# Spreading the experts' token weights by DMA from memory in place of a product on TensorE

## The chip, the cores and the metric

The kernel runs on one core of one Trainium2 chip. The metric is the device time of one execution in microseconds. TensorE is named PE in the rows, VectorE DVE, ScalarE ACT, GpSimd POOL and SyncE SP.

## The reference

Four layers follow each other on a residual stream `x` of 4096 tokens with 128 channels (8 sequences of 512). Each layer adds an attention or state-space block and a feed-forward block, both fed with the normalized stream. All numbers are float32. The change touches the feed-forward block of the layer with index 2, a mixture of 64 experts:

```python
logits = x @ gate_w.T                       # n tokens, E = 64 experts
scores = sigmoid(logits)
...                                         # 4 of 8 groups, then the best K = 8 experts of a token
topk_w = topk_w / (topk_w.sum(-1) + 1e-20) * 2.5
...                                         # an expert takes its first CAP = 128 tokens
g = einsum('ech,ehi->eci', buf, w_gate)     # H = 128, I = 64
u = einsum('ech,ehi->eci', buf, w_up)
y = einsum('eci,eih->ech', silu(g) * u, w_down)
out = zeros.at[token].add(y_slots * w_slot)
```

## The kernel before

`layer2` normalizes `x`, turns it to channels on partitions (`xnT`, 128 x 4096), runs the attention and then `l2_moe`. The layers are separated by barriers of all engines, and so are the parts of `l2_moe`.

The first part of `l2_moe` is the routing. It ends with `CT` (64 x 4096): for each expert (partition) and token (column) the weight with which the expert's result counts, zero where the token doesn't go there (L1842). The weights of the experts, `wg`, `wu` and `wd`, are loaded meanwhile (`sp_load`, L1731 to L1734).

The second part computes all experts for all tokens, in 256 steps. A step is a pair of experts `p` (32 of them, 2 x 64 = 128 channels) for a sequence `b` of 512 tokens. Two slots work in turn, slot 0 on the even sequences and slot 1 on the odd ones, each with four of the eight PSUM banks. `order` is written out by `rounds`: pair of slot 0, pair of slot 1, scale of slot 0, scale of slot 1, and so on; every engine follows that order.

- TensorE (`pe`), for a pair: it waits until the slot's pair before has been scaled, multiplies `wg` and `wu` with `xnT` into two banks, and then `pick` with `CT` into the third. `pick` (64 x 32 x 128) is made by one copy of VectorE at L1852: for pair `p` it has a one in the row of each of the two experts and in that expert's 64 columns, so that the product has on each of the 128 channels the weight of that channel's expert. This third product signals `pair_mm`. Behind it stands `down` for the slot's pair before: four products of `h` with `wd`, accumulated in the fourth bank over the 32 pairs.
- ScalarE (`act`) waits for `pair_mm` and writes `g`, the Silu of the first bank (L1906).
- VectorE (`dve`) multiplies `g` with the second bank into `h` (L1916), and `h` with the third bank (L1918), which signals `scaled`.
- After 32 pairs the sum of the fourth bank is added to `x` (L1921), and the slot goes on with the sequence after the next.

All products are called from helpers, `mm` at L108 and `tr` at L113. A float32 matmul stands in the trace as two passes, so `wd,h` counts eight in a step and the others two. SP has no work in the second part.

Of the kernel before, what the change touches and what calls it, by code (L numbers as in the profile page):

```python
# [7 lines left out]
F32 = mybir.dt.float32  # L8
# [3 lines left out]
ALU = mybir.AluOpType  # L12
AX = mybir.AxisListType

P = 128
NB, SEQ = 8, 512
NT = NB * SEQ
# [17 lines left out]
class Core:  # L35
# [31 lines left out]
    def sb(self, ctx, name, shape, dt=F32):  # L67
        n = self.used[name] = self.used.get(name, 0) + 1
        return ctx.enter_context(self.nc.sbuf_tensor(f"{name}_{n}", shape, dt))
# [17 lines left out]
def ordinals(order):  # L87

    seen, nth = {}, {}
    for name, item in order:  # L90
        seen[name] = nth[name, item] = seen.get(name, 0) + 1
    return nth
# [14 lines left out]
def mm(c, out, lhsT, rhs, start=True, stop=True):  # L107
    return c.pe.matmul(out, lhsT, rhs, start=start, stop=stop, skip_group_check=True)  # L108
# [145 lines left out]
def x_of(x, b):  # L254
    return x[:, TPS * b:TPS * (b + 1), :].rearrange("p a d -> p (a d)")
# [1457 lines left out]
def l2_moe(c, ins, x, xnT):  # L1713
    E, K, G, TG, CAP, SCALE = 64, 8, 8, 4, 128, 2.5
    EG, I = E // G, 64
    with ExitStack() as ctx:
        sb = lambda name, shape, dt=F32: c.sb(ctx, name, shape, dt)
# [4 lines left out]
        CT = sb("CT", [E, NT])  # L1722
# [124 lines left out]
            dve_route(c.dve)  # L1847
            c.barrier()

        pick = sb("pick", [E, E // 2, 2 * I])  # L1850
        slots = [dict(bank=4 * s, g=[sb("g", [P, SEQ]) for _ in range(2)], h=[sb("h", [P, SEQ]) for _ in range(2)]) for s in range(2)]
        c.dve.tensor_copy(pick[:, :, :].rearrange("p a (b i) -> p (a b) i", i=I), c.ident[0:E, 0:E].unsqueeze(2).to_broadcast([E, E, I]))  # L1852
        c.pe.wait_ge(loaded, 64)
        c.barrier()

# [13 lines left out]
        order = [s for r in rounds([list(steps(s)) for s in range(2)], (0, 0)) for s in r]  # L1869
        nth = ordinals(order)  # L1870
        pair_mm, gated, scaled, all_down, added = (c.sem("l2f_" + n) for n in ("pair_mm", "gated", "scaled", "all_down", "added"))

        def pe(e):
            def down(b, p):
                sl = slots[b % 2]
                e.wait_ge(scaled, nth["scale", (b, p)])
                for t in range(TPS):
                    i = mm(c, c.ps[:, sl["bank"] + 3, t * P:(t + 1) * P], sl["h"][p % 2][:, t * P:(t + 1) * P], wd[:, p, :], False, p == LAST)
                return i

            for name, it in order:
                if name == "pair":
                    b, p = it
                    bk = slots[b % 2]["bank"]
                    xs = xnT[:, b * SEQ:(b + 1) * SEQ]
                    if p:
                        e.wait_ge(scaled, nth["scale", (b, p - 1)])
                    else:
                        if b >= 2:
                            e.wait_ge(added, nth["end", b - 2])  # L1890
                        mm(c, c.ps[:, bk + 3, :], zeros[:, :], zeros[:, 0:P].unsqueeze(1).to_broadcast([P, 4, P]), True, False)
                    for j, wt in enumerate((wg, wu)):
                        mm(c, c.ps[:, bk + j, :], wt[:, 2 * p:2 * p + 2, :].rearrange("p a i -> p (a i)"), xs)
                    mm(c, c.ps[:, bk + 2, :], pick[:, p, :], CT[:, b * SEQ:(b + 1) * SEQ]).then_inc(pair_mm)
                    if p:
                        down(b, p - 1)
                elif name == "end":
                    down(it, LAST).then_inc(all_down)

        def act(e):  # L1900
            for name, it in order:
                if name == "pair":
                    b, p = it
                    sl = slots[b % 2]
                    e.wait_ge(pair_mm, nth["pair", it])
                    e.activation(sl["g"][p % 2][:, :], c.ps[:, sl["bank"], :], ACT.Silu).then_inc(gated)  # L1906

        def dve(e):
            for name, it in order:
                if name == "scale":  # L1910
                    b, p = it
                    sl = slots[b % 2]
                    bk, g, h = sl["bank"], sl["g"][p % 2], sl["h"][p % 2]

                    e.wait_ge(gated, nth["pair", it])
                    e.tensor_tensor(h[:, :], g[:, :], c.ps[:, bk + 1, :], ALU.mult).then_inc(own.up())  # L1916
                    e.wait_ge(own.sem, own.n)
                    e.tensor_tensor(h[:, :], h[:, :], c.ps[:, bk + 2, :], ALU.mult).then_inc(scaled)  # L1918
                elif name == "end":
                    e.wait_ge(all_down, nth["end", it])  # L1920
                    e.tensor_tensor(x_of(x, it), x_of(x, it), c.ps[:, slots[it % 2]["bank"] + 3, :], ALU.add).then_inc(added)  # L1921

        pe(c.pe)
        act(c.act)
        dve(c.dve)
        c.barrier()

# [9 lines left out]
def layer2(c, ins, x):  # L1937
    with ExitStack() as ctx:
        xnT = c.sb(ctx, "xnT", [P, NT])
        normal_by_channel(c, x, xnT)  # L1940
        with ExitStack() as actx:
            wo = output_weights(c, actx, ins)
            l2_attention(c, ins, x, xnT, wo)
        l2_moe(c, ins, x, xnT)
# [398 lines left out]
```

## Time and profile before

| | us |
|---|---|
| Median of 3 runs (11199.04 to 11212.17) | 11209.55 |
| The profiled execution's own time | 11207.88 |
| Its span | 11206.6 |
| The loop over the pairs, first product to last addition | 9479.8 to 10478.9 |
| TensorE busy in the whole span | 9283.9 |

The span begins with the profile's first instruction, and all places in time are counted from there. Busy shares over the span are averages over four layers; the change is in one stage of about 1000 us of it. Records of matmuls overlap a little, since they are pipelined, so that distances between starts are a better measure than lengths.

### The profile page before, as it was taken

What the parts mean: (1) busy time and instruction counts of PE and PEld (TensorE: products, weight loads), DVE (VectorE), ACT (ScalarE), POOL (GpSimd) and SP (SyncE); (2) the same over time, 40 slices, a digit from 0 to 9 for tenths busy, and PEclk for the clock granted to TensorE, in tenths of its full rate; (3) what the DMA queues carried; (4) which work ended last, traced back from release to release, by engine and by line L of the source; (5) the groups of instructions that cost most, each with busy time, mean ns of one, the idle gap of its engine ahead of it and who ended that gap; (6) DMA issues with size and microseconds to landing.
All of it is one profiled execution on the core that took longest, in us unless ns stands there. A gap on an engine that the chain in (4) does not pass through costs nothing. (4 is left out here: it accounts for less than half of the span.)

```text
span 11206.6 us, 230654 instructions
## 1 busy us (share of the span) xinstructions
PE 9283.9 (83%) x100567; PEld 6535.0 (58%) x100567; DVE 8443.4 (75%) x11447; ACT 4719.4 (42%) x8947; POOL 3874.1 (35%) x1555
## 2 busy tenths in 40 slices
PE   5664788799999999999995888888888886999746
PEld 3442223466666666666663777777777775444315
DVE  4558688777878878888784999999999997333352
ACT  4431322455555555555553444444444442111211
POOL 0000000222222222222231888888888883000000
PEclk8775877899999999999997999999999998999867
DMA  0000000111111111111110000000000001000000
GB/s 9 1 3 0 4 0 0 40 28 36 26 27 37 26 39 27 37 26 28 25 26 20 1 1 1 1 1 1 1 1 1 1 1 23 1 0 1 4 2 8
DMA packets 124289, 144.49 MB, mean 13 GB/s; under 512 B 49659, under 2 KB 73609, under 8 KB 122508
## 3 DMA queue, kind: packets, MB, share of 16 engines
q1 hardware_dynamic: 123276, 129.72, 4.7%
q8 instruction: 790, 12.94, 0.5%
q14 instruction: 223, 1.83, 0.1%
HBM read 33.13 MB, written 2.10 MB: 3 GB/s over the span
## 5 line engine op out<-in xcount | busy, mean ns | idle before, releaser
L1634 POOL TENSOR_TENSOR E<-K,X 128x2048 f32<-128x2048 f32 (+9 forms) x768 | 2722.5, 3574 | 668.1 <-DVE EV L1667 345.8
L1323 POOL TENSOR_TENSOR B<-raw,rot 128x512 f32<-128x512 f32 x768 | 1147.4, 1517 | 2812.6 <-DVE raw L1361 2812.6
L1618 ACT ACTIVATE E<-E 128x512 f32<-128x512 f32 (+63 forms) x4096 | 1355.0, 407 | 1682.4 <-DVE E L1658 1682.4
L1557 PE MATMUL ps<-ident,E 128*128 128x128 f32 (+15 forms) x10240 | 1377.2, 290 | 448.4 <-ACT E L1618 447.0
L1557 PEld LDWEIGHTS ps<-ident,E 128*128 128x128 f32 (+15 forms) x10240 | 1183.3, 138 | 551.0 <-ACT E L1618 508.7
L1658 DVE TENSOR_TENSOR E<-E,ps 128x2048 f32<-128x2048 f32 (+9 forms) x768 | 1316.6, 1714 | 6.5 <-POOL E L1634 6.5
L1667 DVE TENSOR_TENSOR EV<-E,ps 128x2048 f32<-128x2048 f32 (+9 forms) x768 | 1306.5, 1701 | 0.0
L1557 PE MATMUL ps<-ident,EV 128*128 128x128 f32 (+15 forms) x10240 | 1292.6, 279 | 0.0
L1557 PEld LDWEIGHTS ps<-ident,EV 128*128 128x128 f32 (+15 forms) x10240 | 1148.9, 134 | 31.5
L108 PE MATMUL ps<-qkv,xsT 128*128 128x512 f32 (+1 forms) x3072 | 1113.5, 605 | 54.2 <-ACT kT L1287 42.0
L113 PE MATMUL ps<-ident,E 128*128 128x128 f32 x4352 | 637.2, 297 | 246.9 <-DVE E L424 198.6
L113 PEld LDWEIGHTS ps<-ident,E 128*128 128x128 f32 x4352 | 542.3, 153 | 359.7 <-DVE E L424 223.2
L1161 PE MATMUL ps<-ident,A 128*128 128x128 f32 x3072 | 715.1, 279 | 27.1 <-issue 15.0
L1161 PE MATMUL ps<-ident,B 128*128 128x128 f32 x3072 | 709.5, 277 | 2.0 <-issue 1.9
L1916 DVE TENSOR_TENSOR h<-g,ps 128x512 f32<-128x512 f32 x256 | 176.0, 687 | 619.9 <-ACT g L1906 619.9
L108 PEld LDWEIGHTS ps<-qkv,xsT 128*128 128x128 f32 (+1 forms) x3072 | 361.6, 165 | 405.7 <-issue 326.0
L1361 DVE TENSOR_TENSOR raw<-raw,inv 128x1024 f32<-128x1024 f32 x384 | 557.9, 1453 | 17.9 <-DVE inv L878 0.4
L1367 DVE TENSOR_TENSOR A<-raw,rot 128x1024 f32<-128x1024 f32 x384 | 570.4, 1486 | 1.0
L1276 ACT ACTIVATE B<-ps 128x1024 f32<-128x1024 f32 x384 | 392.4, 1022 | 387.0 <-PE ps L108 385.7
L1161 PEld LDWEIGHTS ps<-ident,A 128*128 128x128 f32 x3072 | 440.1, 143 | 119.1 <-issue 104.2
L1906 ACT ACTIVATE g<-ps 128x512 f32<-128x512 f32 x256 | 152.9, 597 | 836.5 <-PE ps L108 836.5
L1350 DVE TENSOR_REDUCE ss<-B 128x16 f32<-128x1024 f32 x384 | 451.3, 1197 | 63.2 <-ACT B L1276 63.2
(392 smaller groups left out, 15385.3 us busy)
## 6 DMA issues: line engine op xcount, KB each, us to landing
V<-V SPq DMA_DIRECT2D x1440, 64.0 KB, 2.1
qkv<-in_L_ffn_Wqkv SPq DMA_DIRECT2D x6, 1536.0 KB
wo<-in_L_ffn_Wo SPq DMA_DIRECT2D x6, 512.0 KB
rot<-in_rotary SPq DMA_DIRECT2D x24, 128.0 KB
wo<-in_L_attn_Wo SPq DMA_DIRECT2D x128, 4.0 KB
wd<-in_L_ffn_w_down SPq DMA_DIRECT2D x2, 1024.0 KB, 16.0
out<-x SPq DMA_DIRECT2D x1, 2048.0 KB
w<-in_L_ffn_W SPq DMA_DIRECT2D x6, 341.0 KB
```

The lines of the kernel that those rows point to most:

```text
L108: return c.pe.matmul(out, lhsT, rhs, start=start, stop=stop, skip_group_check=True)
L113: return c.pe.transpose(out, in_, c.ident[0:k, 0:k])
L1161: i = e.matmul(c.ps[:, bk + h // 4, (h % 4) * P:(h % 4 + 1) * P], sl[term][:, j, 2 * h:2 * h + 2, :].rearrange("p a d -> p (a d)"), c.iden ...
L1323: i_ = e.tensor_tensor(sl["B"][:, j, :, o:o + 32], sl["raw"][:, j, :, i:i + 32], w["rot"][:, 2 + j, t, o:o + 32].unsqueeze(1).to_broadcast ...
L1350: e.tensor_reduce(ss[:, j, :], B[:, j, :, :], AX.X, ALU.add).then_inc(own.up())
L1361: e.tensor_tensor(raw[:, j, :, :], raw[:, j, :, :], inv[:, j, :].unsqueeze(2).to_broadcast([P, HEADS, HD]), ALU.mult).then_inc(unit)
L1367: e.tensor_tensor(A[:, j, :, :], raw[:, j, :, :], w["rot"][:, j, t, :].unsqueeze(1).to_broadcast([P, HEADS, HD]), ALU.mult).then_inc(cosines)
L1557: i = c.pe.matmul(c.ps[0:r, sl["bank"] + bank, q:q + P], by_key(buf, nk, n)[:, k, q:q + r], c.ident[:, :], start=k0 + k == 0 and q == 0, s ...
L1618: i = e.activation(E[:, k, 0:seen(k0 + k)], E[:, k, 0:seen(k0 + k)], ACT.Exp)
L1634: e.tensor_tensor(E, keys.unsqueeze(2).to_broadcast(shape), bound.unsqueeze(1).to_broadcast(shape), ALU.subtract).then_inc(differences)
L1658: e.tensor_tensor(E, E, c.ps[:, sl["bank"] + Q_BANK, 0:n].unsqueeze(1).to_broadcast([P, nk, n]), ALU.mult).then_inc(scaled)
L1667: e.tensor_tensor(by_query(Vs[it % VB], nk, n), by_query(Es[it % EB], nk, n), values.unsqueeze(2).to_broadcast([P, nk, n // HH, HH]), ALU. ...
```

## The change

The third product and `pick` are taken out. `CT` is written to memory once, as `rows` (64 x 4096), after the routing's barrier. From there SP reads, for each sequence and each quad (four pairs, that is eight experts), the quad's weights into a tile `spread` (128 x 4 x 512): one DMA for the 64 partitions of the even experts, one for the 64 of the odd ones. Each DMA reads four rows of 512 numbers, 64 times over, with a zero step in its outermost dimension. A slot has two such tiles; a tile is refilled once the last pair of the quad before the last has been scaled. VectorE's second product takes its factor from `spread` in place of the third bank, after a wait for the tile's transfers, and the product of `wu` now signals `pair_mm`.

```diff
-        pick = sb("pick", [E, E // 2, 2 * I])
+
+        QUAD, QUADS = 4, E // 2 // 4
+        spread = [[sb("spread", [P, QUAD, SEQ]) for _ in range(2)] for _ in range(2)]
...
-        c.dve.tensor_copy(pick[:, :, :].rearrange("p a (b i) -> p (a b) i", i=I), c.ident[0:E, 0:E].unsqueeze(2).to_broadcast([E, E, I]))
+        rows, rows_there = c.nc.dram_tensor("l2f_rows", [E, NT], F32).ap(), c.sem("l2f_rows")
+        c.sp.dma_start(rows, CT[:, :]).then_inc(rows_there, 16)
...
+        spread_there = [[c.sem(f"l2f_spread{s}{k}") for k in range(2)] for s in range(2)]
+
+        def sp(e):
+            e.wait_ge(rows_there, 16)
+            by_half = rows.rearrange("(p a) n -> a p n", a=2)
+            for n in range(NB // 2 * QUADS):
+                for s in range(2):
+                    b, q = s + 2 * (n // QUADS), n % QUADS
+                    if n >= 2:
+
+                        e.wait_ge(scaled, nth["scale", (s + 2 * ((n - 2) // QUADS), (n - 2) % QUADS * QUAD + QUAD - 1)])
+                    for a in range(2):
+                        src = by_half[a:a + 1, q * QUAD:(q + 1) * QUAD, b * SEQ:(b + 1) * SEQ].to_broadcast([I, QUAD, SEQ])
+                        e.dma_start(spread[s][n % 2][a * I:(a + 1) * I, :, :], src).then_inc(spread_there[s][n % 2], 16)
...
-                        mm(c, c.ps[:, bk + j, :], wt[:, 2 * p:2 * p + 2, :].rearrange("p a i -> p (a i)"), xs)
-                    mm(c, c.ps[:, bk + 2, :], pick[:, p, :], CT[:, b * SEQ:(b + 1) * SEQ]).then_inc(pair_mm)
+                        i = mm(c, c.ps[:, bk + j, :], wt[:, 2 * p:2 * p + 2, :].rearrange("p a i -> p (a i)"), xs)
+                    i.then_inc(pair_mm)
...
-                    e.tensor_tensor(h[:, :], h[:, :], c.ps[:, bk + 2, :], ALU.mult).then_inc(scaled)
+                    n = b // 2 * QUADS + p // QUAD
+                    e.wait_ge(spread_there[b % 2][n % 2], 32 * (n // 2 + 1))
+                    e.tensor_tensor(h[:, :], h[:, :], spread[b % 2][n % 2][:, p % QUAD, :], ALU.mult).then_inc(scaled)
```

## Rows read from the trace of the kernel before

**Rows 1.** The page's first part: busy us, share of the span, instructions.

```profile
PE 9283.9 (83%) x100567; PEld 6535.0 (58%) x100567; DVE 8443.4 (75%) x11447; ACT 4719.4 (42%) x8947; POOL 3874.1 (35%) x1555
```

**Rows 2.** Busy us of each engine in stretches of the stage, clock, DMA share, GB/s.

```profile
9480.00:9490.00 10.00, 9.55 (x18) 3.17 (x17) 2.74 (x4) 2.48 (x3) 0.00 (x0) 0.83 0.00 1
...
9740.00:9985.00 245.00, 243.44 (x890) 118.27 (x889) 87.59 (x128) 37.62 (x63) 0.00 (x0) 1.00 0.00 1
```

**Rows 3.** Timeline, TensorE's products of one step: start, us, instructions.

```profile
9569.43 1.02 PE L108 MATMUL ps<-xnT,wg 128*128 128x512 f32 x2
9570.29 1.02 PE L108 MATMUL ps<-xnT,wu 128*128 128x512 f32 x2
9571.24 1.12 PE L108 MATMUL ps<-CT,pick 64*128 64x512 f32 x2
9572.29 1.16 PE L108 MATMUL ps<-wd,h 128*128 128x128 f32 x8
9573.29 1.02 PE L108 MATMUL ps<-xnT,wg 128*128 128x512 f32 x2
```

**Rows 4.** Groups of instructions, 9440 to 10520: busy us, mean ns, idle before, releaser.

```profile
L108 PE MATMUL ps<-CT,pick 64*128 64x512 f32 x512 | 287.3, 641 | 0.0
L108 PE MATMUL ps<-xnT,wg 128*128 128x512 f32 x512 | 263.4, 596 | 0.4 <-DVE h L1918 0.4
...
L1918 DVE TENSOR_TENSOR h<-h,ps 128x512 f32<-128x512 f32 x256 | 175.8, 687 | 8.8
```

**Rows 5.** Timeline, TensorE's weight loads in the step of rows 3.

```profile
9571.24 0.29 PEld L108 LDWEIGHTS ps<-CT,pick 64*128 64x128 f32 x2 [0.76 <-issue]
9572.29 0.97 PEld L108 LDWEIGHTS ps<-wd,h 128*128 128x128 f32 x8 [0.76 <-issue]
```

**Rows 6.** Timeline, last layer's feed-forward block: products, first load behind; two windows' ends.

```profile
11087.09 2.74 PE L108 MATMUL ps<-xnT,w 128*128 128x512 f32 x6
...
11089.24 0.19 PEld L108 LDWEIGHTS ps<-w,a 128*128 128x128 f32 x1 [0.24 <-issue]
11089.67 0.61 PE L108 MATMUL ps<-w,a 128*128 128x128 f32 x4
...
11089.67 1.05 PE L108 MATMUL ps<-w,a 128*128 128x128 f32 x8
```

**Rows 7.** Timeline, ScalarE and VectorE in a step.

```profile
9902.84 0.60 ACT L1906 ACTIVATE g<-ps 128x512 f32<-128x512 f32 x1 [3.26 <-PE ps L108]
...
9904.19 0.69 DVE L1918 TENSOR_TENSOR h<-h,ps 128x512 f32<-128x512 f32 x1
```

**Rows 8.** SP's issue of `taps`, and stretches behind it, columns as rows 2.

```profile
10507.29 0.43 SPq L1964 DMA_DIRECT2D taps<-in_L_attn_conv_w  x1
...
10508.50:10509.50 1.00, 0.00 (x0) 0.00 (x0) 0.00 (x0) 0.00 (x0) 0.00 (x0) 1.00 0.99 395
10509.50:10510.50 1.00, 0.00 (x0) 0.00 (x0) 0.00 (x0) 0.00 (x0) 0.00 (x0) 1.00 0.88 297
```

**Rows 9.** The stretch in which the loads of `wd` end, columns as rows 2.

```profile
9404.00:9416.00 12.00, 0.00 (x0) 0.00 (x0) 11.76 (x14) 0.00 (x0) 0.00 (x0) 0.50 1.08 169
```

**Rows 10.** TensorE beside a load of weights in another layer: stretch, product.

```profile
4088.00:4096.00 8.00, 7.14 (x166) 5.42 (x166) 5.20 (x6) 3.39 (x5) 0.90 (x1) 1.00 0.82 268
...
L108 PE MATMUL ps<-qkv,xsT x4: 592/592/595, 4089.2 to 4090.4; 128*128 128x512 f32 x4
```

**Rows 11.** The output's transfer: a stretch of it, and SP's wait for it.

```profile
11199.00:11203.00 4.00, 0.00 (x0) 0.00 (x0) 0.00 (x0) 0.00 (x0) 0.00 (x0) 0.66 1.03 291
...
SPq L2325 <- DMA out<-x: 8.3, 1, 8.3
```

**Rows 12.** Timeline, the start of the stage.

```profile
9477.44 2.29 DVE L1852 COPY pick<-ident 64x4096 f32<-64x4096 f32 x1
...
9489.21 0.69 DVE L1918 TENSOR_TENSOR h<-h,ps 128x512 f32<-128x512 f32 x1
...
9492.23 1.02 PE L108 MATMUL ps<-xnT,wg 128*128 128x512 f32 x2
```

More of the change, by code:

```diff
@@ L1921, in dve @@
                     e.tensor_tensor(x_of(x, it), x_of(x, it), c.ps[:, slots[it % 2]["bank"] + 3, :], ALU.add).then_inc(added)
+        sp(c.sp)
         pe(c.pe)
```

## The prediction

> **What bounds the kernel now.** I read the page's engine shares first, then the stage that the diff touches by stretches, its groups of instructions, one step of it in order of time, and last the transfers elsewhere in the kernel that resemble the new ones. TensorE is the busiest engine of the whole kernel [rows 1], but a share over 11 ms says nothing of one stage. Inside the loop over the experts, from 9490 us on, TensorE is busy 243 of 245 us at a granted clock of 1.00, VectorE 88 us and ScalarE 38 us; the DMA engines have a share of 0.00 [rows 2]. So this loop is as long as TensorE's work in it, and nothing else is near.
>
> One step (one pair of experts for one sequence, 256 of them) repeats every 3.86 us: the gate product at 9569.43, up at 9570.29, `pick` at 9571.24, down at 9572.29, the next gate product at 9573.29 [rows 3]. The gaps are 0.86, 0.95, 1.05 and 1.00 us. The stage's group of `pick` products, 512 records at 641 ns [rows 4], overstates them, since neighbours overlap: I go by the starts.
>
> **Removed: the `pick` product.** Its own gap is 1.05 us. There is more, and it is seen in the weight loads. The loads of `pick` and of the first down product begin only when their matmuls begin, after 0.76 us without one [rows 5]. Between products with 128 rows the load comes a pass early: in the last layer six passes of a 128x512 product take from 11087.09 to 11089.67, 0.43 us each up to the start of the 128-column products behind them, whose first load stands at 11089.24, a pass ahead [rows 6]. `pick` has 64 rows, and each change of form costs: up lasts 0.95 instead of 2 x 0.43 = 0.86 (0.09 lost), and the down products take 1.00 where eight passes spaced as those in the last layer, (1.05 - 0.61) / 4 = 0.11 from the rows of eight and of four of them, take 0.89 (0.11 lost). With `pick` gone, up and down have one form and stand as in [rows 6]. New step: 0.86 + 0.86 + 0.89 = 2.61 us, a gain of 1.25 a step, of which 1.05 is certain if TensorE still bounds, and 0.20 rests on the analogy.
>
> Does it still bound? VectorE does two products of 687 ns a step (the second is shown [rows 4], the first has the same mean), 1.4 of 2.61 us; ScalarE 0.60. The second product now reads two tiles in SBUF in place of one in PSUM; I keep 0.69. Its added wait for `spread_there` queues behind it only VectorE's next products. A sequence's own chain from the end of up: 0.17 until the matmul's end, 0.63 for ScalarE with its hand-over and twice 0.72 for VectorE (its second product starts 1.35 behind ScalarE's start, and lasts 0.69 [rows 7]), about 2.3 us with the hand-over to TensorE. TensorE meanwhile does down of this sequence, gate and up of the other, and its down: 0.89 + 1.72 + 0.89 = 3.5 us. Cover remains, 1.2 us. If it were gone, each microsecond of chain over 3.5 would cost one per two steps.
>
> **Added: the transfers.** 64 groups (8 sequences x 8 quads) of two DMAs of 0.52 MB, 67 MB in all, on SP's queue, which has nothing else to do in this stage. A buffer is freed when its quad's last pair is scaled, and the next use of it is one quad later: 4 pairs x 2 sequences x 2.61 = 20.9 us for both sequences' 2.1 MB. So 10.4 us for 1.05 MB, 100 GB/s, is the need. No row shows this transfer. Fast bound: `taps` is also a broadcast of one row of memory to all partitions, outermost step zero, 0.5 MB; the two microseconds in which it must pass (it is issued at 10507.29 behind a 0.25 MB load) show 395 and 297 GB/s, mean 346 [rows 8]. At that rate a group takes 3.0 us. Slow bound: the two 1 MB loads of `wd`, each into 64 partitions as here, but in 512-byte runs, are the last of their queue and fill 9404 to 9416 at 169 GB/s [rows 9]: 6.2 us. Both are under 10.4, so all groups after the first are hidden. If this cover is gone, the step is a quarter of a group's time. SP's issues, 0.43 us each [rows 8], 128 of them, delay nobody.
>
> The slower load [rows 9] is the one into 64 partitions, and the fast one [rows 8] goes to 128. The Trainium skill ("SBUF — State Buffer", section "Door 1: The DMA port swizzle") says that 64 partitions reach only 8 of 16 ports, with 196 GB/s measured at 1 MiB, and that two transfers to the two halves serialize. By that rule, which speaks against the fast bound, a group would take 5.4 us, still hidden, and the second sequence's group would land 4.8 us later than at the rate of [rows 8]; the trace's slow load, at 169 GB/s, is on the rule's side.
>
> Do the transfers slow the engines? At 268 GB/s, TensorE's 128x512 products last 592 to 595 ns [rows 10], as in this stage (wg 596 [rows 4]). I take nothing.
>
> **The start.** `CT` is done just before the copy that makes `pick` starts at 9477.44; this copy (2.3 us) goes [rows 12], so TensorE starts at about 9477.5 instead of 9479.8. But the weights must go to memory and come back first. `rows` is 1.05 MB from 64 partitions. `out` (2.1 MB) moved at 291 GB/s, 7.2 us, and was awaited 8.3 us after its issue of 0.4 us [rows 11]: 1.5 us stand around a transfer. `rows` then takes 1.5 + 3.6 = 5.1 us (at 291) or 7.7 us (at 169). The first group takes 4.5 or 7.7 us, the other sequence's lands 3.0 or 6.2 us later. From 9477.5 that is 9490.1 or 9499.1 us for the second sequence, whose second product on VectorE stood at 9489.21; the second sequence's second gate product, at 9492.23 before, follows at 9490.8 or 9499.8, that is -1.4 or +7.6 us. Middle +3. TensorE idles some microseconds here; the granted clock was 0.83 in the ten microseconds from 9480 before [rows 2], and a pause brings the half rate back for about a step: +2, from 0 to 3. I take +5 (from -1.4 to +10.6).
>
> **Unchanged:** the eight sequence ends with their waits for the addition, and everything outside the stage.
>
> **The sum**, against the profiled execution (span 11206.6, time 11207.9; the median of the runs shown, 11209.55, is 0.015% from it): 253 steps lie behind that second gate product. 253 x 1.245 (3.86 - 2.615, two passes at 0.86, 0.86 and eight at 0.112) = 315. 11207.9 - 315 + 5 = 10898 us.
>
> **Rivals.**
> *A. The loss at the change from up to down stays.* Up and down are parted by a wait on `scaled`; if the down products' load is not pulled ahead, 0.20 of each step stays: 253 x 1.05 = 266, 10947 us. For it: the 0.76 us gaps of [rows 5]. Against: in [rows 6] such a wait lies between too, and the load is early. Chance 0.08.
> *B. The DMA is the bound, yet the kernel is faster.* Half the rate of [rows 9], 85 GB/s, makes 12.4 us a group, 64 x 12.4 = 794 us for the 986 us from 9492 to 10478: 11207.9 - 192 + 8 = 11024 us. For it: all engines read the same 2 KB at once. Against: `taps` did that at 346 GB/s. Chance 0.07.
> *C. Slower: the copies don't spread over the DMA engines*, because the source's outer step is zero. Place: each group; price at one engine's share, 346 / 16 = 22 GB/s: 48 us a group, 64 x 48 = 3070 us where 986 were, 13300 us. It decides from 986 / 64 = 15.4 us a group on, 68 GB/s. Against: `taps` again, whose outer step is zero too. Chance 0.05.
> *D. A sequence's chain binds:* the second product slowed by the DMA's writes. At 1.2 us more than 0.69 it begins to cost; at 2 us more, 0.4 us a step, 10999 us. No row speaks for it. Chance 0.03.
> The forecast has 0.77.
>
> **How the numbers follow.** The forecast's own range: the start gives -6.4 to +5.6, the step's 0.01 us of reading 253 x 0.01 = 2.5: 10889 to 10906; the 1.7 us between the profiled execution and the median widen it to 10887 and 10908. With A above it, which takes it to 10950, 0.85 is held, and B is left out. Chances: about 0.2% is what a measurement of this kernel can tell from no change. Faster by more: the forecast, A, B but for a little, and D, 0.93. Within it: B at about 68 GB/s, 0.02. Slower: 0.05.
>
> **What would show it.** In the changed kernel's stage: gate starts every 2.61 us; no load gap of 0.76 ahead of down; two matmul records fewer in each step; VectorE waiting for ScalarE, not for `spread`, except once at the start, there 1 to 9 us; DMA at about 100 GB/s through the stage, in bursts with pauses between them; the stage from 9477.5 to about 10168. Wrong would be: a DMA share near 1 all through (B or C), a step of 2.81 (A), TensorE waiting for VectorE each step (D).

## The result

The changed kernel takes 10895.33 us, the median of 4 runs (10885.53 to 10901.75), where the kernel before takes 11210.86 us (11199.04 to 11226.41) beside it. The ratio is 0.9714, 95% interval 0.9699 to 0.973: 2.9% faster. The profiled execution took 10901.75 us, its span is 10900.5.

The page's first part of the changed kernel (busy us, share of the span, instructions) answers to [rows 1]; the stretches (us, busy of PE, PEld, DVE, ACT and POOL, clock, DMA share, GB/s) to [rows 2]; the groups to [rows 4].

```profile
PE 8973.2 (82%) x100055; PEld 6482.0 (59%) x100055; DVE 8434.8 (77%) x11446; ACT 4719.9 (43%) x8947; POOL 3877.3 (36%) x1555
```

```profile
9480.00:9490.00 10.00, 5.62 (x9) 1.94 (x7) 0.69 (x1) 2.48 (x3) 0.00 (x0) 0.67 0.59 132
9490.00:9500.00 10.00, 4.49 (x12) 2.37 (x12) 1.29 (x2) 0.60 (x1) 0.00 (x0) 0.59 0.92 200
...
9740.00:9985.00 245.00, 243.27 (x1119) 154.04 (x1118) 129.44 (x188) 55.52 (x93) 0.00 (x0) 1.00 0.46 100
```

```profile
L108 PE MATMUL ps<-xnT,wg 128*128 128x512 f32 x512 | 264.9, 599 | 10.8 <-DVE h L1938 10.8
...
L1938 DVE TENSOR_TENSOR h<-h,spread 128x512 f32<-128x512 f32 x256 | 177.1, 692 | 22.2 <-DMA spread<-l2f_rows 13.4
L1934 DVE TENSOR_TENSOR h<-g,ps 128x512 f32<-128x512 f32 x256 | 175.9, 687 | 303.9 <-ACT g L1924 303.9
```

TensorE is as full as before, 243 of 245 us, and VectorE has 129 us of work in the stretch instead of 88: its instructions for a pair are the same two, and more pairs fall into the stretch. The DMA engines now move 100 GB/s. The only waits for a transfer are two, 13.4 us in all, and the 10.8 us in which TensorE waits for VectorE hang on them.

One step in order of time, products and then weight loads, answers to [rows 3] and [rows 5]:

```profile
9568.86 1.02 PE L108 MATMUL ps<-xnT,wg 128*128 128x512 f32 x2
9569.72 1.02 PE L108 MATMUL ps<-xnT,wu 128*128 128x512 f32 x2
9570.58 1.05 PE L108 MATMUL ps<-wd,h 128*128 128x128 f32 x8
9571.47 1.02 PE L108 MATMUL ps<-xnT,wg 128*128 128x512 f32 x2
```

```profile
9570.15 0.19 PEld L108 LDWEIGHTS ps<-wd,h 128*128 128x128 f32 x1 [0.24 <-issue]
9570.58 0.86 PEld L108 LDWEIGHTS ps<-wd,h 128*128 128x128 f32 x7 [0.24 <-issue]
```

The gaps are 0.86, 0.86 and 0.89, 2.61 us in all. The first load for down stands a pass (0.43 us) ahead of its product, where it began with it before.

The start, all engines in order of time, answers to [rows 12] (SPq is SP's queue):

```profile
9474.03 4.42 DVE L1842 SCALAR_TENSOR_TENSOR CT<-mT,wT 64x4096 f32<-64x4096 f32 x1
9478.52 0.53 SPq L1855 DMA_DIRECT2D l2f_rows<-CT  x1
...
9485.36 9.36 SPq L1889 DMA_DIRECT2D spread<-l2f_rows  x8
...
9494.20 0.69 DVE L1938 TENSOR_TENSOR h<-h,spread 128x512 f32<-128x512 f32 x1 [8.75 <-DMA spread<-l2f_rows]
...
9494.95 2.08 PE L108 MATMUL ps<-xnT,wg 128*128 128x512 f32 x2 [9.33 <-DVE h L1938]
...
9500.15 0.69 DVE L1938 TENSOR_TENSOR h<-h,spread 128x512 f32<-128x512 f32 x1 [4.66 <-DMA spread<-l2f_rows]
...
9500.90 1.12 PE L108 MATMUL ps<-xnT,wg 128*128 128x512 f32 x2 [1.47 <-DVE h L1938]
```

`CT` ends 1.15 us later here than before (9478.45 against 9477.30), so I count from there. The write has landed 6.9 us after `CT`'s end, the first group 15.7 us, the second sequence's 21.7. The second sequence's second gate product, 9500.90, stands 22.45 us after `CT`'s end; it stood 14.93 us after it before. The gate products of the first sequence's second pair take 2.08 us for two passes in place of 1.02, the half rate (the granted clock is 0.59 in the stretch from 9490 to 9500, in which TensorE first stood idle for 9.33 us). It costs nothing there: the next thing that TensorE needs is the second sequence's scaling, which waits for its transfer until 9500.15, and from 9500.90 on the products have the full rate again.

So the profiled stage, from `CT`'s end to the end of the last addition, goes from 1001.6 to 693.7 us: 7.5 us lost at the start, 315.4 us gained behind it (986.7 to 671.2). The rest of the span is 1.8 us longer.

### The profile page after: what moved, and what is told of

It reads as the page before. It is cut to its first block and busy times, and to the rows that moved or that the text cites. A ratio compares the mean times of both kernels' runs of the same rounds, so it can differ in the third digit from the quotient of the medians.

```text
span 10900.5 us, 230014 instructions
## 1 busy us (share of the span) xinstructions
PE 8973.2 (82%) x100055; PEld 6482.0 (59%) x100055; DVE 8434.8 (77%) x11446; ACT 4719.9 (43%) x8947; POOL 3877.3 (36%) x1555
## 5 line engine op out<-in xcount | busy, mean ns | idle before, releaser
L1161 PEld LDWEIGHTS ps<-ident,B 128*128 128x128 f32 x3072 | 442.1, 144 | 55.4 <-issue 55.1
L1293 ACT ACTIVATE V<-ps 128x1024 f32<-128x1024 f32 x192 | 196.7, 1025 | 576.2 <-PE ps L108 366.9
```

The lines of the kernel that those rows point to most:

```text
L1161: i = e.matmul(c.ps[:, bk + h // 4, (h % 4) * P:(h % 4 + 1) * P], sl[term][:, j, 2 * h:2 * h + 2, :].rearrange("p a d -> p (a d)"), c.iden ...
```

## The experiments

Two lengths are used throughout, both read from such rows as above: the *start*, from `CT`'s end to the fourth gate product (the second sequence's second pair), and the *loop*, from there to the end of the last addition in the stage. Total times of single runs of one kernel differ by up to 37 us, so effects of some microseconds are read in these two lengths.

**The changed kernel once more, no edit.**

> The changed kernel once more, beside the three below on one chip, so that differences of some microseconds can be read. Every theory: ratio to the kernel before 0.9714 as measured; step 2.61 us, one long wait at the start.

Measured: 10895.88 us, ratio 0.9731 (0.9718 to 0.9744) to 11202.09. Start 22.13, loop 671.24 us. It repeats, the loop to the hundredth.

**The product out, nothing in its place.**

```diff
-                    mm(c, c.ps[:, bk + 2, :], pick[:, p, :], CT[:, b * SEQ:(b + 1) * SEQ]).then_inc(pair_mm)
+                    i.then_inc(pair_mm)
```

> The kernel before with the product of pick and CT and the making of pick left out and nothing in their place (VectorE multiplies with what the third bank happens to hold, so the experts' token weights are left out). My theory (the gain is TensorE's alone, the transfers cost only at the start): step 2.61 us, and the second sequence's second gate product stands about 4.5 us after the stage's first product instead of 22 us in the changed kernel and 12.4 us in the kernel before; 255 x 1.25 = 319 us and 2.3 us of the copy, so about 321 us under the kernel before, and about 10 us under the changed kernel. Rival (the transfers slow the engines in the loop): step under 2.61 here, by more than 10 us under the changed kernel in all. Rival (VectorE's reading of SBUF instead of PSUM is what gained): step above 2.61.

Measured: 10874.86 us, ratio 0.9712 (0.9699 to 0.9725). The gate products at the start, and the last addition:

```profile
9460.14 1.91 PE L108 MATMUL ps<-xnT,wg 128*128 128x512 f32 x2
9463.31 1.02 PE L108 MATMUL ps<-xnT,wg 128*128 128x512 f32 x2
9466.80 1.12 PE L108 MATMUL ps<-xnT,wg 128*128 128x512 f32 x2 [1.61 <-DVE h L1916]
9469.51 1.02 PE L108 MATMUL ps<-xnT,wg 128*128 128x512 f32 x2
...
10139.95 0.69 DVE L1919 TENSOR_TENSOR x<-x,ps 128x512 f32<-128x512 f32 x1 [0.65 <-PE ps L108]
```

The loop is 10140.64 - 9469.51 = 671.13 us, against 671.24 with all transfers, and VectorE's second product, which still reads PSUM here, lasts 686 ns against 692. So the transfers and SBUF in place of PSUM together move the loop by 0.1 us: its gain is TensorE's alone. The start is 9.98 us. My 4.5 us from the stage's first product to the fourth gate product was wrong (it is 9.8, from the product of `zeros` at 9459.74, from which the 22 and 12.4 us are counted too): I had left out that each slot's second pair waits for its first scaling in every version. The stage, 681.1 us, is 320.5 under the kernel before (321 expected) and 12.3 under the changed kernel run beside it (about 10).

**Transfers only at the start.**

```diff
-            for n in range(NB // 2 * QUADS):
+            for n in range(2):
```

> The changed kernel with only the first two quads of each slot loaded (the later ones multiply with these again, so later experts' and sequences' weights are left out). The start is as in the changed kernel, the loop has no transfer from about 9520 us on. My theory: no difference in time, within 1 us in the loop's length (step 2.61, VectorE's second product 692 ns or 687). Rival (contention): each step shorter by what the transfers cost, 0.02 us a step would be 5 us.

Measured: 10886.73 us, ratio 0.9722 (0.9709 to 0.9736). Start 22.13, loop 671.25. The same stretch in the changed kernel, without later transfers, and without any (run before this one):

```profile
9530.00:10100.00 570.00, 564.81 (x2590) 357.20 (x2589) 301.08 (x438) 128.36 (x215) 0.00 (x0) 1.00 0.47 100
```

```profile
9530.00:10100.00 570.00, 564.80 (x2595) 357.43 (x2594) 301.04 (x438) 128.75 (x216) 0.00 (x0) 1.00 0.00 1
```

```profile
9530.00:10100.00 570.00, 564.81 (x2591) 357.17 (x2590) 299.87 (x438) 128.41 (x215) 0.00 (x0) 1.00 0.00 1
```

100 GB/s or none, TensorE is busy for the same 564.8 us. The Trainium skill ("SBUF — State Buffer", section "SBUF: two separate sides") says that engines and DMA reach SBUF by separate ports and don't contend; these rows agree.

**A pick of 128 rows**, in the kernel before: does the change of form cost?

```diff
-        pick = sb("pick", [E, E // 2, 2 * I])
+        pick = sb("pick", [P, E // 2, 2 * I])
+        c.dve.memset(CT[E:P, :], 0.0)
+        c.dve.memset(pick[E:P, :, :], 0.0)
```

> The kernel before with pick and CT on 128 partitions, the lower 64 zero: the same product with 128 rows, so that no product of the loop differs in form. My theory (0.39 us of a step are lost at the two changes of form: 0.09 ahead of pick, 0.19 in and behind it, 0.11 in down): step 3 x 0.86 + 0.89 = 3.47 us, 255 x 0.39 = 99 us under the kernel before, some 2 us of it given back for the zeros. Rival (the early load is missing for another reason, the wait or the semaphore): step 3.86, same time as before.

Measured: 11104.51 us, ratio 0.9924 (0.9909 to 0.9939). Products of a step, and a load:

```profile
9602.24 1.02 PE L108 MATMUL ps<-xnT,wg 128*128 128x512 f32 x2
9603.10 1.02 PE L108 MATMUL ps<-xnT,wu 128*128 128x512 f32 x2
9603.96 1.02 PE L108 MATMUL ps<-CT,pick 128*128 128x512 f32 x2
9604.82 1.05 PE L108 MATMUL ps<-wd,h 128*128 128x128 f32 x8
9605.71 1.02 PE L108 MATMUL ps<-xnT,wg 128*128 128x512 f32 x2
```

```profile
9603.53 0.19 PEld L108 LDWEIGHTS ps<-CT,pick 128*128 128x128 f32 x1 [0.24 <-issue]
```

The step is 3.47 us instead of 3.86 with every product kept, and the load of `pick` now stands a pass ahead. 0.39 us of a step were lost to the form alone; the loop is 98.4 us shorter. The start is 9 us longer than before (23.95 against 14.93): the two zero fills take VectorE 3.47 us each and stand behind 1.0 and 0.8 us of idle time, where I had allowed 2 us for all of it. Twice as many rows in the array, half of them zeros, made the kernel 0.8% faster. So the diff's 1.25 us a step are 0.86 for the product as such and 0.39 for its form. It is the change between 128 and 64 rows that goes with a late load, and not the 64 rows as such: the two loads of `pick`, 184 ns each, stand together in 0.29 us at the start of its first pass [rows 5], so the second of them is early, and late are only the first of `pick` and the first of down.

**A shorter start.** The first eight experts' rows of two sequences (32 KB) are written first, the first pairs have transfers of their own, and most of `CT` is written behind them:

```diff
-        c.sp.dma_start(rows, CT[:, :]).then_inc(rows_there, 16)
+        c.sp.dma_start(rows[0:2 * QUAD, 0:2 * SEQ], CT[0:2 * QUAD, 0:2 * SEQ]).then_inc(head_there, 16)
+        c.sp.dma_start(rows[0:2 * QUAD, 2 * SEQ:], CT[0:2 * QUAD, 2 * SEQ:]).then_inc(rows_there, 16)
...
+            e.wait_ge(head_there, 16)
+            for part, there in ((slice(0, 1), first_there), (slice(1, QUAD), [spread_there[s][0] for s in range(2)])):
+                for s in range(2):
+                    for a in range(2):
+                        src = by_half[a:a + 1, part, s * SEQ:(s + 1) * SEQ].to_broadcast([I, part.stop - part.start, SEQ])
+                        e.dma_start(spread[s][0][a * I:(a + 1) * I, part, :], src).then_inc(there[s], 16)
+            e.dma_start(rows[2 * QUAD:, :], CT[2 * QUAD:, :]).then_inc(rows_there, 16)
```

> The changed kernel with a shorter start: the first 8 experts' rows of the first two sequences (32 KB) are written first and on their own, the first pair of each slot has transfers of its own (2 x 128 KB), then the rest of the first quads, and only then the rest of CT is written. My theory (the start's wait is the 1 MB write and the 1 MB group ahead of the first pair): first wait of VectorE for spread under 3 us instead of 8.8, the second gone or under 1 us, no cold clock after it; 8 to 12 us under the changed kernel. Rival (the wait is fixed latency of two transfers in a row): under 3 us gained.

Measured: 10886.89 us, ratio 0.9716 (0.9701 to 0.9732), where the changed kernel beside it has 0.9731. VectorE's products with `spread` at the start:

```profile
9473.92 0.69 DVE L1950 TENSOR_TENSOR h<-h,spread 128x512 f32<-128x512 f32 x1
...
9479.23 0.69 DVE L1950 TENSOR_TENSOR h<-h,spread 128x512 f32<-128x512 f32 x1 [1.23 <-DMA spread<-l2f_rows]
...
9483.83 0.69 DVE L1950 TENSOR_TENSOR h<-h,spread 128x512 f32<-128x512 f32 x1 [3.21 <-DMA spread<-l2f_rows]
```

Both long waits are gone and the start is 9.98 us, as without any transfer. Three shorter ones stand behind it, which I had not expected, the two shown and one of 2.0 us at 9500.39, 6.5 us in all, and the loop is 674.1, 3.0 us more than without any transfer. Start and loop together are 9.3 us shorter than in the changed kernel beside it. So the wait was mostly the bytes ahead of the first pair; by fixed latency alone under 3 us would have been gained.

**Twice the transfers.**

```diff
-                        e.dma_start(spread[s][n % 2][a * I:(a + 1) * I, :, :], src).then_inc(spread_there[s][n % 2], 16)
+                        for tile in [spread[s][n % 2]] + extra[s][n % 2]:
+                            e.dma_start(tile[a * I:(a + 1) * I, :, :], src).then_inc(spread_there[s][n % 2], 16)
```

> The changed kernel with every transfer of a quad made twice, the second into a tile that nobody reads: 200 GB/s are needed at a step of 2.61. The bursts of the changed kernel ran at 205 to 230 GB/s. My theory (each DMA goes to 64 partitions and moves about 215 GB/s, the cover is 10.4 us for a group): the transfers just fit, step 2.61 to 2.65, DMA share near 1; the start longer by about 10 us. Rival (they slow each other, or the rate under load is lower, 170 GB/s): step 2 x 1.05 / 0.17 / 4 = 3.1 us, 120 us longer.

**2.75 times the transfers** (the same edit with a second extra tile, of three pairs).

> As e5_twice, with a third copy of three pairs of the four: 2.75 times the bytes. My theory: the transfers are the bound, 2.88 MB in a quad at 215 GB/s, 13.4 us, step 3.35 us: about 190 us over the changed kernel plus 17 us of start, still some 100 us under the kernel before. Rival (the rate is that of 128 partitions, 346 GB/s and more, since the two halves run at once): step stays 2.61.

Measured: 10910.12 us, ratio 0.9749 (0.9735 to 0.9764) for twice, and 11116.91 us, ratio 0.9935 (0.992 to 0.995) for 2.75 times. The same stretch of both:

```profile
9530.00:10100.00 570.00, 564.20 (x2590) 356.95 (x2589) 300.05 (x437) 128.59 (x216) 0.00 (x0) 1.00 1.02 198
```

```profile
9530.00:10100.00 570.00, 473.27 (x1974) 293.50 (x1973) 227.03 (x333) 97.96 (x164) 0.00 (x0) 0.92 1.06 210
```

Twice the bytes are all but hidden at a DMA share of 1.02: the step stays 2.61, the loop is 674.2 (2.9 us more, with some short waits of VectorE for transfers, 6 us in all), and the start is 11 us longer (33.5), where about 10 were expected. 2.75 times is past the point: 210 GB/s is all that arrives. The loop is 869.6 us, 198.4 more than in the changed kernel; spread over its 252 further steps that is 0.79 us each, a step of 3.40 us (3.35 expected). The start is 45.7 us, 23.5 more where 17 were expected, and the whole lies 75 us under the kernel before in place of some 100. TensorE's waits bring its mean clock down to 0.92. The cover that the prediction claimed is there, and it is a factor of two wide, no more.

**What limits a group's rate?** Four runs. The first and the last send the even expert's weights to the odd expert's channels too, and the third sends other wrong rows.

```diff
-                    for a in range(2):
-                        src = by_half[a:a + 1, q * QUAD:(q + 1) * QUAD, b * SEQ:(b + 1) * SEQ].to_broadcast([I, QUAD, SEQ])
+                    src = by_half[0:1, q * QUAD:(q + 1) * QUAD, b * SEQ:(b + 1) * SEQ].to_broadcast([P, QUAD, SEQ])
```

> The changed kernel with one DMA per quad into all 128 partitions in place of two of 64 (the even expert's weights go to the odd expert's channels too, so those are wrong). Same bytes, same 2 KB pieces. My theory (64 partitions halve the rate): bursts at 340 GB/s or more instead of 215, the first group lands in 4.5 us instead of 8.8, the start shortens by about 6 us, the step stays 2.61. Rival (the rate is set by the 2 KB pieces or by all engines reading one row at once): bursts stay near 215 and the start as it is.

```diff
-        rows, rows_there = c.nc.dram_tensor("l2f_rows", [E, NT], F32).ap(), c.sem("l2f_rows")
+        rows, rows_there = c.nc.dram_tensor("l2f_rows", [NB, 2, E // 2, SEQ], F32).ap(), c.sem("l2f_rows")
...
+                        src = rows[b:b + 1, a, q * QUAD:(q + 1) * QUAD, :].rearrange("o p n -> o (p n)").to_broadcast([I, QUAD * SEQ])
```

> The changed kernel with rows laid out in memory so that the four rows that one DMA spreads lie behind each other: 64 copies of one 8 KB piece instead of 64 x 4 pieces of 2 KB at a stride of 32 KB (CT is written by two DMAs, even and odd experts). Same bytes, same tiles, same waits. Measured so far: groups arrive at 150 to 230 GB/s with two DMAs of 64 partitions and with one of 128 alike, so the partitions don't set it. Theory 1 (the 2 KB pieces at one stride, read by all engines at once, set it): 300 GB/s or more in the bursts, the start some 5 us shorter. Theory 2 (the broadcast of one place in memory sets it): as before, 150 to 230. The step stays 2.61 by both.

```diff
+                        src = rows.rearrange("e (w n) -> e w n", n=SEQ)[:, (n + a) % 2::2, :]
```

> The changed kernel where each partition reads four 2 KB pieces of a row of its own in place of a row that all share (wrong weights; 64 partitions, same bytes and pieces). Theory 1 (2 KB pieces at a stride): bursts stay at 150 to 230 GB/s. Theory 2 (all engines read the same place): 300 GB/s or more, and the start some 4 us shorter. A rate of about 215 in both this and the other one would leave the 64 partitions, with which the run with 128 partitions disagrees in part. The step stays 2.61.

```diff
+                        src = rows[b:b + 1, 0, q * QUAD:(q + 1) * QUAD, :].rearrange("o p n -> o (p n)").to_broadcast([P, QUAD * SEQ])
```

> One DMA per quad into all 128 partitions, and 64 (here 128) copies of one 8 KB piece: both edits of the two runs before together (the even expert's weights go to the odd expert's channels too). Measured: 64 partitions in 2 KB pieces, the packets take twice the shortest time and the DMA engines are full at about 210 GB/s; 128 partitions in 2 KB pieces, the packets take the shortest time, 84 ns, but the engines are half idle at about 170 GB/s for most of a group; 64 partitions in 8 KB pieces, full from the first microsecond at about 220. Theory (two limits, one of the partitions reached, one of how fast pieces of 2 KB are handed to the engines): with both gone 340 GB/s or more through the burst, a group of 1.05 MB lands in about 4.7 us, the second sequence's second gate product 3 to 5 us earlier than in the run with 8 KB pieces alone. Rival (the broadcast's one source limits it): stays at about 220 GB/s.

These are the DMA lines of a stretch of 22 us in 40 slices (busy share in tenths, GB/s), in this order: the changed kernel, all partitions, one piece of 8 KB, own rows, wide and long.

```profile
DMA  0000000124789795679689999997750000000000
GB/s 0 0 0 0 0 0 0 30 34 153 171 194 160 127 212 48 101 164 197 108 305 324 227 194 182 242 168 179 186 123 15 0 0 0 0 0 0 0 0 0
```

```profile
DMA  0000000000000000015447779678998965653000
GB/s 4 0 0 0 0 0 0 0 0 0 0 0 0 0 0 0 0 56 194 179 164 127 227 171 153 127 160 179 317 339 313 313 227 160 186 153 97 0 11 7
```

```profile
DMA  0000000000000099989999999999987000000100
GB/s 0 0 0 0 0 0 0 0 0 0 0 0 0 0 238 402 238 164 209 268 194 223 209 238 238 194 209 223 238 179 149 0 0 0 0 0 0 30 0 0
```

```profile
DMA  8300000000000000000002899999999999999986
GB/s 160 67 26 0 0 0 0 0 0 0 0 0 0 0 0 0 0 0 0 0 0 63 298 220 235 186 212 205 205 197 220 238 197 220 190 227 220 223 160 115
```

```profile
DMA  0000000000000000000009589997899900000000
GB/s 0 0 0 0 0 0 0 0 0 0 0 0 0 0 0 0 0 0 0 0 0 179 164 357 462 417 447 223 357 462 402 358 30 0 0 0 0 0 0 0
```

| | us | ratio, interval | start, us | issue to landing, median us |
|---|---|---|---|---|
| changed kernel again | 10895.88 | 0.9731, 0.9718 to 0.9744 | 22.13 | 8.5 |
| all partitions | 10883.74 | 0.9723, 0.9707 to 0.9739 | 20.94 | 8.4 |
| one piece | 10889.59 | 0.9722, 0.9707 to 0.9737 | 20.14 | 6.9 |
| own rows | 10887.94 | 0.9728, 0.9712 to 0.9744 | 20.50 | 7.7 |
| wide and long | 10890.71 | 0.9722, 0.9708 to 0.9737 | 17.40 | 4.7 |

The last column is for one DMA, which carries the whole group (1 MB) with all partitions and in wide and long, and half of it in the others.

Two different limits are to be seen. One is a full share at about 215 GB/s: the one piece and the own rows, both into 64 partitions, run so for nearly the whole burst, and with 128 partitions in 8 KB pieces it is gone (357 to 462 GB/s in most slices). From 9530 to 10100 the same bytes take a DMA share of 0.46 in one piece and 0.26 in wide and long. The Trainium skill ("SBUF — State Buffer", section "Door 1: The DMA port swizzle") has 64 partitions at half the ports, and behind it, in section "Can I just issue two DMAs to hit both halves?", two halves in a row; the traces agree, with about 215 for its 196. The other is about 150 GB/s (mostly 100 to 210 in a slice) at a share of mostly 4 to 9 tenths: the engines are not full, and still no more arrives. It is there in the first half of a burst in the changed kernel and with all partitions, where 2 KB pieces at a stride are read by all copies; it is not there with 8 KB in one piece, nor in own rows, whose pieces are 2 KB too, so that 2 KB by itself doesn't bring it. Own rows changed two things, though: nothing is shared, and the four pieces of a partition lie 4 KB apart in place of 32. Whether the sharing is needed stays open. Both my theories had named one cause: all partitions alone shortened the start by 1.2 us instead of 6, one piece alone by 2.0 instead of 5, and together they give 4.7. Length, stride and sharing were not tried one by one. In all of them the step is 2.61 and the loop 671.1 to 671.3; their total times don't differ by more than their intervals.

**Short start and 8 KB pieces together**, the version meant to be best (the edits of both; reference's result).

> The version meant to be best, with the reference's result: the start of the run with the short start (a small write, first pairs on their own) and the 8 KB pieces. The short start had stage and loop 3 us over the run without any transfers, because the other three pairs of the first quads came 1.2 and 3.2 us late. With longer pieces they come earlier: 1 to 3 us under the run with the short start, 10 to 12 us under the changed kernel in the stage, ratio to the kernel before about 0.971. If the small writes' own latency (four of them, one behind the other) eats it: as the run with the short start.

Measured: 10886.89 us, ratio 0.9721 (0.9705 to 0.9737). Start 9.98, loop 672.5, stage 682.5 us: 1.6 us under the short start alone, as expected, 11 us under the changed kernel, and 1.4 us over the run without any product or transfer. In total times this can't be told from the short start. Both beat the kernel before by 2.8%; that they beat the changed kernel rests on the profile's lengths.

## Why the prediction was right

- **TensorE bounds the stage and goes on bounding it.** Shown: 243 of 245 us, and a loop that doesn't change when the transfers go.
- **The product's gap, 1.05 us, and 0.20 us for the form.** Step 2.61 forecast, 2.61 measured; 315 us forecast for 253 steps, 315.4 measured. The analogy with the last layer [rows 6] was the right row, and the 128-row `pick` shows the cause by itself. Rival A (0.20 stays, 10947 us) fell: the load comes a pass early although a wait lies between. The prediction counted only 0.20 as form; the run with 128 rows shows that 0.19 of the gap of 1.05 belonged to it too.
- **VectorE and the sequence's chain have room.** 0.69 kept, 0.692 measured; in the loop VectorE waits 1.2 us a step for ScalarE and never for `spread`. Rival D fell.
- **The transfers are hidden.** Need 100 GB/s forecast and measured. The two bounds, 346 GB/s from [rows 8] and 169 from [rows 9], hold between them what came: the burst of the changed kernel shown above moves 2.1 MB in some 12 us, about 175 GB/s, and 198 were held with twice the bytes, so the factor in hand was two. Rivals B and C fell: the broadcast spreads over all engines.
- **The start: +5 us forecast, +7.5 measured**, within its -1.4 to +10.6, and both of its terms were mis-sized. The transfers had +3, the middle of two bounds, and made all of the 7.5: the write took 6.9 us (5.1 to 7.7 forecast), the first group 8.8 (4.5 to 7.7) and the second sequence's 5.95 more (3.0 to 6.2), 21.7 in all, where the slow bounds sum to 21.6. That the first group passes even its slow bound fits the slow first half of a burst, which no row of before showed: in 8 KB pieces it landed after 7.1 us. The clock had +2 and cost nothing: TensorE fell to the half rate for one pair, as reckoned, but within the wait for the second sequence's transfer. VectorE waited twice (8.75 and 4.66 us), where the prediction had one wait.
- **DMA seen beside it:** SP's issue of a spread transfer took 0.62 us at the median instead of 0.43, and cost nothing.

The sum is 3 us from the median, and that is in part luck. Against the profiled execution (10901.75 us), counted from that of the kernel before, it is 3.8 us too low: 2.5 from the start and 1.8 from the rest of the span, less 0.4 that the loop gained beyond the forecast. The median happens to lie 6.4 us under that execution.

## What to carry to other kernels

Where TensorE bounds, price a product by the distance between starts, and look whether its form differs from its neighbours': a product with fewer rows can cost more than one padded with zeros. Moving a broadcast to idle DMA engines is worth its product as long as the bytes needed per step stay under what such a transfer reaches, here 210 GB/s into 64 partitions; measure how far off that point is by doubling the bytes. A round trip through memory is paid once, at the start, by everything queued ahead of the first use: send that first piece on its own.

## What the hardware showed that I had not expected

- A 64-row product between 128-row ones cost 0.39 us of a 3.86 us step, with the weight loads no longer ahead of their products; padded to 128 rows it cost nothing beyond its 0.86 us.
- Copies of one row of memory in 2 KB pieces, 32 KB apart, arrived in the first half of a burst at about 150 GB/s with the DMA engines mostly at 4 to 9 tenths, while 8 KB pieces, or 2 KB pieces that are not shared and 4 KB apart, filled them at about 215, and 8 KB pieces into 128 partitions reached 357 to 462 in most slices.
- DMA engines at a share of 1.02 from 9530 to 10100 took nothing from TensorE's products: 2.61 us a step with none, 100 and 198 GB/s.
